# Six of 32 wide tiles written by VectorE instead of ScalarE, and GpSimd's arithmetic moved to VectorE

**Trace summary.** One profiled execution on the slowest core, in us unless ns is written; L12 is line 12 of the kernel. 1 busy time (PEld: TensorE's weight loads), 2 busy tenths in 40 slices (PEclk: granted clock), 3 DMA queues, 4 the chain that ended last, 5 costly groups with the idle time before them and its releaser, 6 DMA issues.

```text
span 1233.2 us, 49197 instructions
## 1 busy us (share of the span) xinstructions
PE 1004.7 (81%) x22886; PEld 413.0 (33%) x22886; DVE 948.7 (77%) x1301; ACT 1143.2 (93%) x1077; POOL 300.6 (24%) x264
## 2 busy tenths in 40 slices
PE   3348898888989898888989888888989888898981
PEld 2123333333334333333334333333333333333330
DVE  7977778698778988789876998789786998687001
ACT  3579999999999999999999999999999999999990
POOL 3010111062113412143212422134210522133105
PEclk8669999999999999999999999999999999999995
DMA  9988667866787578666876787667776867770000
GB/s 219 223 148 139 114 111 124 138 113 114 156 139 119 94 137 172 118 108 123 148 140 112 121 138 148 114 122 128 120 152 121 137 115 144 126 139 3 20 3 9
DMA packets 77917, 150.01 MB, mean 122 GB/s; under 512 B 10960, under 2 KB 11024, under 8 KB 77584
## 3 DMA queue, kind: packets, MB, share of 16 engines
q0 software_dynamic: 65536, 134.23, 63.3%
q1 hardware_dynamic: 12176, 12.63, 3.4%
HBM read 278.94 MB, written 2.13 MB: 228 GB/s over the span
## 4 chain that ended last, share of the span: by engine, by line
ACT 45%; issue 40%; PE 4%; DMA 4%; DVE 4%; POOL 2%; SPq 0%; POOLq 0%; ACTq 0%; DVEq 0%
ACT probs L414 42%; DMA marks<-in_adj_dram 3%; ACT tile_ps L405 2%; DVE junk L508 2%; PE h_ps L766 2%; PE tile_ps L748 1%; PE den_ps L776 1%; DVE marks L499 1%; DMA ent_sb<-n_L_gnn_entity_embs_dram 1%; POOL marks L245 0%; POOL shift_diag L291 0%; ACT y_b L393 0%; PE h_ps L791 0%; SPq L216 0%; POOL e_rstd L334 0%
## 5 line engine op out<-in xcount | busy, mean ns | idle before, releaser
L508 DVE CUSTOM_DVE_ANT_0 junk<-v_bcast,marks 128x2048 bf16<-128x2048 bf16 (+1 forms) x376 | 616.3, 1695 | 1.0
L405 ACT ACTIVATE tile_ps<-w_bcast,v_col 128x1024 f32<-128x1024 f32 x512 | 572.2, 1118 | 16.5
L414 ACT ACTIVATE probs<-tile_ps,v2k_col 128x1024 f32<-128x1024 f32 x512 | 561.3, 1096 | 8.0 <-PE tile_ps L748 7.9
L766 PE MATMUL h_ps<-probs,ent_sb 128*32 128x512 f32 x4096 | 534.6, 594 | 0.5 <-issue 0.3
L748 PE MATMUL tile_ps<-shift_diag,marks 128*32 128x128 bf16 x16384 | 330.9, 221 | 181.9 <-ACT tile_ps L405 134.2
L748 PEld LDWEIGHTS tile_ps<-shift_diag,marks 128*32 128x32 bf16 x16384 | 240.5, 97 | 552.5 <-ACT tile_ps L405 494.4
L499 DVE TENSOR_SCALAR marks<-marks 128x2048 bf16<-128x2048 bf16 x240 | 220.8, 969 | 115.2 <-DMA marks<-in_adj_dram 115.2
L776 PE MATMUL den_ps<-probs,ones_f 128*32 128x512 f32 x2048 | 266.6, 592 | 0.0
L254 POOL DMA_DIRECT2D marks<-in_adj_dram x120 | 96.8, 811 | 628.8 <-PE tile_ps L748 582.6
L776 PEld LDWEIGHTS den_ps<-probs,ones_f 128*32 128x32 f32 x2048 | 63.1, 110 | 157.8 <-issue 157.4
L766 PEld LDWEIGHTS h_ps<-probs,ent_sb 128*32 128x32 f32 x4096 | 93.3, 110 | 4.4 <-issue 4.2
(11 more groups left out here) (93 smaller groups left out, 346.3 us busy)
## 6 DMA issues: line engine op xcount, KB each, us to landing
marks<-in_adj_dram POOLq DMA_DIRECT2D x128, 1024.0 KB, 13.4
w_bcast<-w_kept_rows SPq DMA_DIRECT2D x8, 512.0 KB, 11.8
ent_sb<-n_L_gnn_entity_embs_dram SPq DMA_DIRECT2D x4, 512.0 KB, 6.8
probs<-in_x_dram SPq DMA_DIRECT2D x1, 2048.0 KB, 11.3
x_now<-in_x_dram SPq DMA_DIRECT2D x8, 256.0 KB, 9.9
out_dram<-y_b SPq DMA_DIRECT2D x8, 256.0 KB, 7.7
marks<-in_L_gnn_a_dram SPq DMA_DIRECT2D x2, 0.2 KB, 2.3
w_kept_rows<-w_rows SPq DMA_DIRECT2D x1, 32.0 KB, 6.4
```

Source lines behind the costliest of these rows:

```text
L405: nc.scalar.activation(tile_ps[t % 2][:, :], w8_bcast[:, s % 2, :], ACT.Relu, bias=v8_col[:, j:j + 1]).then_inc(written, 1)
L414: nc.scalar.activation(probs[:, t % RING, :], tile_ps[t % 2][:, :], ACT.Exp, bias=v2k_col[:, j:j + 1])\
L508: nc.vector.tensor_tensor_reduce(out=junk[:, n % 2, 0:width], in0=v_bcast[:, first:first + width], in1=marks[slot(g)][:, b, at:at + width] ...
L766: mm = nc.tensor.matmul(h_ps[u % 2][h * F + k * G:h * F + (k + 1) * G, :], ent_sb[:, j, k * G:(k + 1) * G], probs[:, t % RING, h * HB:(h + ...
```

**Starting point.**

| | before |
|---|---|
| median of 3 runs | 1233.19 us (1232.38 to 1233.25) |
| profiled execution, its own time | 1235.03 us |
| its span | 1233.2 us |
| granted TensorE clock, mean | 0.969 of full |
| ScalarE (ACT) busy | 1143.2 us, 93% |
| TensorE (PE) busy | 1004.7 us, 81% |
| VectorE (DVE) busy | 948.7 us, 77% |
| GpSimd (POOL) busy | 300.6 us, 24% |
| DMA queue that loads the adjacency | 134.23 MB, 63.3% of 16 engines' span |

**Task.**

```python
def _L0_gnn_ref(item_embs, entity_embs, adj, W, a):     # item_embs = x (8192, 64), adj (8192, 8192) int32
    Wh = item_embs @ W
    We = entity_embs @ W
    a1, a2 = a[:F_out, 0], a[F_out:, 0]
    scores = (Wh @ a1)[:, None] + (We @ a2)[None, :]
    e = jnp.where(scores > 0, scores, 0.2 * scores)
    e = jnp.where(adj > 0, e, -9000000000000000.0)
    attention = jax.nn.softmax(e, axis=1)
    h_prime = attention @ entity_embs + item_embs
    return jax.nn.elu(h_prime)

x = _layernorm(x + _L0_gnn_ref(x, L0_gnn_entity_embs, adj, L0_gnn_W, L0_gnn_a), axis=-1)
```

**Modification.** Tiles 2, 13, 17, 21, 25 and 29 of each period are written by VectorE (`write`), as `max(w8, -v8) + vk`, into a third pair of banks, `dve_ps`; their Exp has no bias. The other 26 stay with ScalarE in the two old pairs. `h_ps` and `den_ps` are one bank each, and the transposed sums go into `dve_ps` between tile 2 and tile 13. ScalarE copies the sums, after tile 2 of the next period. The products are held back by four steps and spread over steps 4 to 33. VectorE takes GpSimd's arithmetic, but for the `pow`, and makes `shift_diag` itself.

```diff
+    BY_DVE = 2, 13, 17, 21, 25, 29
+    TURN_AT = 5, 6, 7, 8
+    HOLD = 4
+    COPY_AT = 2
+    def pieces_by(step):
+        last = UT + HOLD - 2
+        loads = [UT / (UT + 1) if m in TURN_AT else 2.0 for m in range(HOLD, last)]
+        done = sum(loads[0:max(0, step - HOLD)]) / sum(loads)
+        return int(PV * done + 0.5) if step < last else PV
...
-        tile_ps = [pb(f"tile_ps{i}", [P, SB], fp32) for i in range(2)]
-        h_ps = [pb(f"h_ps{i}", [P, HB], fp32) for i in range(2)]
-        den_ps = [pb(f"den_ps{i}", [P, HB], fp32) for i in range(2)]
+        act_ps = [pb(f"act_ps{i}", [P, SB], fp32) for i in range(2)]
+        dve_ps = pb("dve_ps", [P, SB], fp32)
+        h_ps = pb("h_ps", [P, HB], fp32)
+        den_ps = pb("den_ps", [P, HB], fp32)
...
-        TURN_AT = 7, 9, 11, 13
-        EXP_AT = 21
+        EXP_AT = 20
# GpSimd: diag_shift, h_and_x, elu_and_x, centre and normalise go; it keeps the loads and
+            def root(s):
+                pool.wait_ge(epi_step, s * NEPI + EPI_VAR)
+                pool.tensor_tensor(e_rstd[:, :, :], e_a[:, :, :], minus_half[:, :, :], ALU.pow).then_inc(rstd_ready, 1)
# ScalarE
             def exp_of_h(s):
-                nc.scalar.activation(y_b[:, :, :], y_a[:, :, :], ACT.Relu, scale=-1.0).then_inc(elu_exp, 1)
-                nc.scalar.activation(y_c[:, :, :], y_b[:, :, :], ACT.Exp, scale=-1.0).then_inc(elu_exp, 1)
+                nc.scalar.activation(y_c[:, :, :], y_b[:, :, :], ACT.Exp).then_inc(elu_exp, 1)
+            def copy_sums(u):
+                act.wait_ge(pv_done, (u + 1) * PV)
+                if u:
+                    act.wait_ge(epi_ready, u * HN)
+                nc.scalar.activation(den_sb[:, :], den_ps[:, :], ACT.Copy)
+                nc.scalar.activation(hsum[:, :], h_ps[:, :], ACT.Copy).then_inc(copied, 1)
...
                 for t in range(UT):
-                    if t + 1 < UT:
-                        relu(u, t + 1)
-                    elif u + 1 < NU:
-                        relu(u + 1, 0)
+                    if by_act(t) and nth_of_act(u, t) + 1 < NU * NA:
+                        relu(nth_of_act(u, t) + 1)
                     exp(u, t)
+                    if u and t == COPY_AT:
+                        copy_sums(u - 1)
# VectorE
+                nc.vector.tensor_tensor(shift_diag[:, u % 2, :, :],
+                                        ident_b[:, :].rearrange("p (o n) -> p o n", o=1).broadcast_to([P, NB, P]),
+                                        e_round[:, :, :].broadcast_to([P, NB, P]), ALU.mult).then_inc(shift_ready, 1)
...
+            def write(u, i):
+                if i:
+                    dve.wait_ge(exp_done, u * UT + BY_DVE[i - 1] + 1)
...
+                nc.vector.tensor_scalar(dve_ps[:, :], w8_bcast[:, s % 2, :], nv8_col[:, j:j + 1],
+                                        vk_col[:, j:j + 1], ALU.max, ALU.add).then_inc(dve_written, 1)
# VectorE, the period: cleans and maxima as before, in smaller groups, with the writes between them
+                if more:
+                    clean_half(a, 0, range(HN))
+                    maxes_of_half(a, 0, range(HN))
+                if u:
+                    clear_den(u - 1)
                 if s and side == 1:
-                    mean_of_y(s - 1)
+                    elu_and_mean(s - 1)
+                if more:
+                    clean_half(a, 1, low)
+                    maxes_of_half(a, 1, range(HN))
+                    clean_half(a, 1, high)
+                    maxes_of_rows(a, third)
                 if u and side == 1:
                     read_first(s)
                 elif u:
                     join(s - 1)
+                write(u, 1)
+                if s and side == 0:
+                    add_first(s - 1)
+                if s and side == 1:
+                    variance(s - 1)
+                if more:
+                    maxes_of_rows(a, fourth)
+                write(u, 2)
+                if more:
+                    clean_half(b, 0, range(HN))
+                    maxes_of_half(b, 0, range(HN))
+                if s and side == 1:
+                    normalise(s - 1)
+                write(u, 3)
+                if more:
+                    clean_half(b, 1, low)
+                    maxes_of_half(b, 1, range(HN))
+                write(u, 4)
+                if more:
+                    clean_half(b, 1, high)
+                    maxes_of_rows(b, third)
+                write(u, 5)
+                if more:
+                    maxes_of_rows(b, fourth)
                     guard(v)
                     if v % H:
                         differences(v // H)
+                    write(v, 0)
# TensorE
-            def products(u, t):
-                weighted(u, t)
-                if t % 2:
-                    counted(u, t // 2)
+            def products(u, step):
+                for n in range(pieces_by(step), pieces_by(step + 1)):
+                    if n % 3 < 2:
+                        weighted(u, n // 3 * 2 + n % 3)
+                    else:
+                        counted(u, n // 3)
...
-                    if t:
-                        products(u, t - 1)
-                    elif u:
-                        products(u - 1, UT - 1)
+                    if u:
+                        products(u - 1, UT + t)
+                    products(u, t)
                     if u and t in TURN_AT:
                         turn(u - 1, TURN_AT.index(t))
```

More of the change, by code:

```diff
@@ L56, in gat_resnorm_kernel, with by_act, nth_of_act, act_tile @@
     LOW = -3.0e38
+    BY_DVE = 2, 13, 17, 21, 25, 29
+    TURN_AT = 5, 6, 7, 8
+    HOLD = 4
+    COPY_AT = 2
+    def by_act(t):
+        return t not in BY_DVE
+    ND = len(BY_DVE)
+    NA = UT - ND
+    def nth_of_act(u, t):
+        return u * NA + sum(by_act(k) for k in range(t))
+    def act_tile(n):
+        u, k = divmod(n, NA)
+        return u * UT + [t for t in range(UT) if by_act(t)][k]
+    def pieces_by(step):
[3 more added lines that the diff above has]
+        return int(PV * done + 0.5) if step < last else PV
     x_rows = x.rearrange("(p n) f -> p n f", p=P)
@@ L100, in gat_resnorm_kernel @@
         v8_col = sb("v8_col", [P, NT], fp32)
+        nv8_col = sb("nv8_col", [P, NT], fp32)
+        vk_col = sb("vk_col", [P, NT], fp32)
         v2k_col = sb("v2k_col", [P, NT], fp32)
@@ L163, in gat_resnorm_kernel @@
         shift_ready = sem("shift_ready")
-        written = sem("written")
+        act_written = sem("act_written")
+        dve_written = sem("dve_written")
+        cleared = sem("cleared")
         masked = sem("masked")
@@ L338, in period @@
[L338 to L358, removed]
@@ L363, in _ @@
                 load_columns(2, h, 1)
[L364 to L370, removed]
+            for g in range(SLOTS, NU * UC):
+                for h in range(2):
+                    pool.wait_ge(masked, (g - SLOTS) * CT + (h + 1) * (CT // 2))
+                    for half in range(2):
+                        load_columns(g, h, half)
+                    if (g - SLOTS) // UC % H and g - SLOTS >= H * UC and (g - SLOTS) % UC == 0 and h:
+                        root((g - SLOTS) // UC // H - 1)
+            for s in range((NU * UC - SLOTS) // UC // H - 1, NS):
+                root(s)
         @block.scalar
@@ L391, in exp_of_h, with relu @@
             def exp_of_h(s):
-                act.wait_ge(pool_epi_step, s * NPOOL + POOL_H)
-                nc.scalar.activation(y_b[:, :, :], y_a[:, :, :], ACT.Relu, scale=-1.0).then_inc(elu_exp, 1)
-                act.wait_ge(elu_exp, s * 2 + 1)
-                nc.scalar.activation(y_c[:, :, :], y_b[:, :, :], ACT.Exp, scale=-1.0).then_inc(elu_exp, 1)
-            def relu(u, t):
+                act.wait_ge(epi_step, s * NEPI + EPI_LOW)
+                nc.scalar.activation(y_c[:, :, :], y_b[:, :, :], ACT.Exp).then_inc(elu_exp, 1)
[5 more added lines that the diff above has]
+                nc.scalar.activation(hsum[:, :], h_ps[:, :], ACT.Copy).then_inc(copied, 1)
+            def relu(n):
+                u, t = divmod(act_tile(n), UT)
                 s, side = divmod(u, H)
-                if t == 0 and side == 0:
+                if n % (H * NA) == 0:
                     act.wait_ge(w8_ready[s % 2], (s // 2 + 1) * 16)
-                if u or t >= 2:
-                    act.wait_ge(exp_done, u * UT + t - 1)
+                if n >= 2:
+                    act.wait_ge(exp_done, act_tile(n - 2) + 1)
                 j = side * UT + t
-                nc.scalar.activation(tile_ps[t % 2][:, :], w8_bcast[:, s % 2, :], ACT.Relu,
-                                     bias=v8_col[:, j:j + 1]).then_inc(written, 1)
+                nc.scalar.activation(act_ps[n % 2][:, :], w8_bcast[:, s % 2, :], ACT.Relu,
+                                     bias=v8_col[:, j:j + 1]).then_inc(act_written, 1)
             def exp(u, t):
@@ L413, in exp @@
                 j = u % H * UT + t
```

(135 more changed lines are left out.)

142 lines of the change are left out of this document (43 added, 99 removed).

**Effect.** The kernel now needs 6.1% less time.

The changed kernel takes 1157.66 us (median of 4 runs, 1155.69 to 1158.41), the kernel before beside it 1233.07 us: a ratio of 0.9387, 95% interval 0.9371 to 0.9403, or 75 us less. The profiled execution took 1157.73 us, with a span of 1155.9 us.

A forecast was written before the change was run, and what follows sets the result against it. The prediction took ScalarE to bound the kernel before, busy 93% of the span. ScalarE alone at 1141 us, plus 16 for TensorE and 29 for VectorE, less 5 for the tail, gave 1181 us, between 1152 and 1222.

The forecast's parts named there:

- the Relus: On ScalarE: 6 of 32 Relus a period leave it, 96 x 1.118 = 107 us saved.
- ScalarE alone would end near 1141 us: ScalarE without waits for other engines: 1233 - 107 + 20 - 5 = 1141 us, a period of about 64.5 us.
- The sum's other terms: On ScalarE: 32 copies of 128x512 sums add 20 us; eight narrow Relus of the ELU go, about 5 us.
- TensorE 1 us a period, 16 us: Tiles 13 to 31: TensorE's step of 1.96 us exceeds ScalarE's mean of about 1.9 us, costing 16 us.
- VectorE's late maxima, 1.8 us a period, 29 us: Period's end: last marks land late, then some 15 us of maxima, guard, write and diagonal follow; cost 29 us.
- The added work: On VectorE: 96 writes, some 88 wide steps from GpSimd and 16 diagonals, less the copies: +170 us on 949.
- its other passes: VectorE's passes beside GpSimd's arithmetic: perhaps 50 us that this arithmetic cost them comes off VectorE's added time.
- The tail gives back about 5 us: End of the kernel: the shorter tail, now on VectorE, gives back about 5 us.

**Why the prediction was right in the time and wrong in its terms.**

The measured time, 1157.7 us, lies below the forecast 1181 us and inside 1152 to 1222 us; faster was right. Three terms were mis-sized, and that the time still fell inside the range is in part luck: the Relus were worth 28 us more than forecast, a loss to VectorE of 29 us did not come, and against them the waits for TensorE cost 40 us more.

**The main cause.** ScalarE bound the kernel, and the change shortens its work in two ways. Six of 32 Relus leave it: with those put back on ScalarE (and the bias put back in their Exps) and all else kept, the kernel took 1203.8 us, so they are worth 46 us as the kernel stands. The other 29 us come without them. About 8 us are the shorter start and tail. The rest is the third pair of PSUM banks: with two pairs, each Relu writes into the banks that the Exp just issued reads, and waits for its end, 1.13 us from start to start where 1.00 us is possible. With three pairs and all Relus on ScalarE this wait stood before 215 Relus; in the kernel before it stood before 496. By the starts in the timeline that is worth 38 us: 24 us where a Relu follows an Exp of other banks at once, and 14 us where a Relu follows a Relu (1.04 us) and an Exp an Exp (1.00 us). The copies of the sums, less the ELU's Relus, take 10 us of them back, and longer waits 6 us. With the wait put back at the first kind of place, on top of the six Relus, the kernel took 1245.0 us, 41 us more: 24 us at those places, 12 us from the added wait instruction at the other Relus, and 5 us in the steps behind. The 14 us are read from the starts alone.

**"ScalarE alone would end near 1141 us."** This step failed in its first term. It took the Relu's mean duration, 1.118 us, times 96: 107 us. In the timeline a tile of VectorE's adds 0.77 us to ScalarE where a tile added 2.18, so 96 x 1.41 = 135 us. A duration is not what an engine saves: what counts is the distance from start to start with and without the instruction, and the wait for the Exp goes with the Relu. Also, the Exp of such a tile has no bias column and took 1021 ns for 1101. The Trainium skill, page "ScalarE: Activation LUTs", section "What ACT_TABLE_LOAD costs", puts one column operand at about 93 ns and the overlap of back-to-back activations at about 93 ns as well; the trace agrees with the first (1110 ns with the bias put back, 89 more) and, where an Exp follows an Exp, with the second (starts 1.00 us apart for durations of 1.10). The bias was worth only 2.3 us in the time (1159.9 us with it). The sum's other terms were near: the copies added 0.97 us a period, 15 us, for 20, and the ELU's Relus 5 us, as forecast.

**"TensorE 1 us a period, 16 us."** The forecast set TensorE's step in tiles 13 to 31, 1.96 us, against 1.9 us of ScalarE and charged the difference. The first was right and the second was not. These 19 tiles took 37.1 us, 1.95 us each (Exp 12 to Exp 31, mean of all periods). But ScalarE alone would do them in 14 x 2.18 + 5 x 0.77 = 34.4 us, 1.81 each. Of the 135 - 15 + 5 = 125 us that ScalarE was freed of, 69 show between the first and the last Exp; 56 went to waits. Taken step by step, each start-to-start time less what the same pair of instructions takes without a wait, 38 us of them lie before the Exps of tiles 13 to 31, 8 us before the copies of the sums, which wait for the last of the products held back, and 8 us before tiles 2 and 6; for the last two the forecast had no term. All these instructions wait for TensorE, and from tile 13 on TensorE never stood idle for a tile. That its time is what ScalarE waits for is borne out by a run that did the marks with 128 columns of weights: about 0.22 us more a tile, and the kernel took 1231.0 us, 73 more, some 11 of them through a lower clock of TensorE.

**"VectorE's late maxima, 1.8 us a period, 29 us."** The forecast had the last marks of a period landing late, and the maxima, the shift and `shift_diag` that follow from them holding up the next period. This step failed: it was 0. TensorE waited for `shift_diag` only at the start, and VectorE's tiles lay ready 2.1 to 3.6 us in the median before TensorE took them. The added work was near the forecast, 165 us for 170 (a write took 1.34 us for the estimated 1.2). But VectorE's busy time rose by 69 us, not by 120, since its other passes got faster than forecast when GpSimd's arithmetic went: the cleans from 969 to 709 ns (240 of them, 62 us) and the maxima from 1695 to 1605 ns (376, 34 us), 96 us for the forecast 50. The kernel before has both cases in its own trace: a clean with no arithmetic of GpSimd beside it took 716 ns on average (166 of them), and one that ran beside it for over half its time 1504 ns (77). The groups before, a pair of cleans alone, and a pair beside GpSimd:

```profile
L508 DVE CUSTOM_DVE_ANT_0 junk<-v_bcast,marks 128x2048 bf16<-128x2048 bf16 (+1 forms) x376 | 616.3, 1695 | 1.0
...
L499 DVE TENSOR_SCALAR marks<-marks 128x2048 bf16<-128x2048 bf16 x240 | 220.8, 969 | 115.2 <-DMA marks<-in_adj_dram 115.2
...
652.01 1.29 DVE L499 TENSOR_SCALAR marks<-marks 128x2048 bf16<-128x2048 bf16 x2 [3.69 <-DMA marks<-in_adj_dram]
...
693.63 2.15 POOL L318 TENSOR_TENSOR y_a<-y_a,y_c 128x512 f32<-128x512 f32 x1
694.57 3.21 DVE L499 TENSOR_SCALAR marks<-marks 128x2048 bf16<-128x2048 bf16 x2
695.86 1.37 POOL L319 TENSOR_TENSOR y_a<-y_a,minus_one 128x512 f32<-128x512 f32 x1
```

The Trainium skill, page "GPSIMD Engine Reference", section "1. Specifications", has GpSimd's SBUF interface shared with VectorE; these rows agree. VectorE's waits for the loads fell from 115 to 33 us. It is near its limit all the same: 43 us more work on it made the kernel 14 us slower, 1172.0 us.

**"The tail gives back about 5 us."** Near: 31.0 to 24.6 us.

**What stays open.** How much of the 56 us is TensorE's work, how much the order of its products, and how much its pauses: gaps of 0.5 to 3 us inside a run of its matmuls, at full clock, with nothing awaited that the trace shows. Taking 75 us of products off TensorE gained only 9 us (1148.5 us), and moving products from the steps behind tile 13 to the steps before it lost 7 (1164.4 us), while the pauses grew from 12.5 to 47 and 32 us. With a quarter of the matmuls for the marks there were none, and moving the products earlier then gained 25 us, 11 of them through TensorE's clock. That the pauses are TensorE waiting for its instructions is made likely by the packets of instructions that land just before they end and by their going when the program was halved. The number of instructions alone does not make them: the kernel before, with 49,197, had 5 (3.6 us in all). What a kernel without pauses and with marks as short as now would take was not tried.

**What to carry to other kernels.**

What an engine saves when an instruction leaves it is read from the starts in its timeline, with the wait that goes along, and not from the mean duration. Two buffers that one engine both writes and reads make each write wait for the read just issued; a third pair, even for a few tiles, took that wait away around those tiles here. When the work of the bounding engine shrinks in one stretch of a period only, look in that stretch for the engine that is next.

**What the runs showed of the hardware.**

- TensorE pauses inside runs of the same instructions for 0.5 to 3 us. In the changed kernel all 13 ended 1.1 to 1.6 us after a 16 KB packet of the instruction queue had landed; with 24,675 instructions in the program in place of 49,251 there were none. The kernel before, with 49,197, had 5, so the number alone does not make them. The longest:

```profile
339.03 0.41 PE L779 MATMUL dve_ps<-shift_diag,marks 128*32 128x128 bf16 x14
342.19 0.46 PE L779 MATMUL dve_ps<-shift_diag,marks 128*32 128x128 bf16 x18 [2.76 <-issue]
```

- The granted TensorE clock fell to half, 1.2 GHz, in nine stretches of 3.4 to 6.8 us after the first Exp; in the kernel before it was at half until 85 us and never after. They begin at tiles 3 to 5, behind steps in which TensorE has marks but no products. The cost was small: 4.4 us of waits before tile 6, over all periods. With marks of 128 columns of weights there were 16 such stretches, and these waits were 15.0 us. One stretch (us, then busy time of PE, PEld, DVE, ACT and POOL, granted clock, DMA share, GB/s):

```profile
613.40:620.20 6.80, 5.61 (x84) 2.59 (x88) 5.67 (x9) 5.70 (x7) 0.00 (x0) 0.50 0.79 148
```

- Marks in 8 matmuls with 128 columns of weights took longer than in 32 with 32 columns: 0.55 us for 0.45, and the product before them 0.98 us for 0.86.

- A clean of VectorE (128x2048 bf16) took 716 ns with no arithmetic of GpSimd beside it and 1504 ns with it, in the same trace of the kernel before; without that arithmetic all of them took 708 ns on average.
